# Three gathered columns of each chunk replaced by one-hot matmuls in a two-layer graph kernel

## The edit

The first three columns of every chunk but the first are no longer gathered. For such a column, the sources' numbers modulo 128 and the part of the block number over 8 form a key; the keys of a column are spread to all partitions by a DMA from DRAM. VectorE makes 13 one-hot matrices of 128 x 128 by comparing them with the keys of the nodes (`make_pick`); TensorE multiplies them by 8 blocks of the table each and adds all 13 in one PSUM bank (`select`); VectorE masks the 8 candidates of 64 numbers and sums them into `zs` (`take`). One-hots have two buffers, the PSUM bank `piece` has one. A `take` stands at three places of a chunk, inside the loops of scans, for the chunk after it. Some small tiles move between PSUM banks and SBUF, some semaphores are merged, and the row-by-row fetches take fresh registers for each batch.

```diff
+    BY_PE = 3
+    DEPTH = 8
+    KEYS = -(-NB // DEPTH)
+    NSEL = BY_PE * (NCH - 1)
...
+        pick = [hn[:, 2 * GB * D + k * KEYS * P:2 * GB * D + (k + 1) * KEYS * P].rearrange("p (t e) -> p t e", e=P)
+                for k in range(2)]
...
+        piece = O0[:, 0:DEPTH * F]
+        bg_result = [E0[:, 0:D], O0[:, 0:D]]
...
-                    sp.load(rows_at, stage[0:1, layer, p0:p0 + RB])
+                    rows_at = load_batch(stage[0:1, layer, p0:p0 + RB])
                     for k in range(RB):
-                        at_byte = sp.snap(rows_at[k], min_val=0, max_val=(N - 1) * 4 * width)
+                        at_byte = sp.snap(rows_at[k], donate=True, min_val=0, max_val=(N - 1) * 4 * width)
...
-                for j in range(C - by_others):
+                first = 0 if isinstance(i, int) and i == 0 and s == 0 else BY_PE
+                for j in range(first, C - by_others):
                     gather(zs[s][:, j, :], zu_rows, idx[s][:, j:j + 1], zs_gathered[s])
...
+            def select(c, s, j):
+                k = (BY_PE * s + j) % 2
+                n = BY_PE * c + j
+                pe.wait_ge(pick_made, n + 1)
+                wait(pe, piece_taken, 2 * n)
+                pe.sem_inc(gate, 1)
+                for t in [0] + list(range(KEYS - 1, 0, -1)):
+                    blocks_of_key = slice(t * DEPTH, min((t + 1) * DEPTH, NB))
+                    mm = pe.matmul(piece[:, 0:len(range(NB)[blocks_of_key]) * F], pick[k][:, t, :], zu[:, blocks_of_key, :],
+                                   start=(t == 0), stop=(t == 1))
+                mm.then_inc(piece_made, 1)
...
+            def before_background(i):
+                for j in range(BY_PE):
+                    select(2 * i, 0, j)
+                select(2 * i + 1, 1, 0)
+
+            def after_background(i):
+                for j in range(1, BY_PE):
+                    select(2 * i + 1, 1, j)
...
+            background(0, before_background, after_background)
+            with pe.Fori(NG, NCH // 2 - 1) as i:
+                before_background(i)
+                after_background(i)
+            for j in range(BY_PE):
+                select(NCH - 2, 0, j)
...
+            def make_pick(c, s, j):
+
+                dve.tensor_tensor(pick[(BY_PE * s + j) % 2], want_row[s][:, j, :].unsqueeze(1).broadcast_to([P, KEYS, P]),
+                                  key.unsqueeze(2).broadcast_to([P, KEYS, P]), ALU.is_equal).then_inc(pick_made, 1)
+
+            def take(i, s, j):
+
+                c = 2 * i + s
+                n = BY_PE * c + j
+                of_depth = piece.rearrange("p (b f) -> p b f", f=F)
+                dve.wait_ge(piece_made, n + 1)
+                dve.tensor_tensor(of_depth, of_depth,
+                                  depth_is[:, bass.ds(n * DEPTH, DEPTH)].unsqueeze(2).broadcast_to([P, DEPTH, F]), ALU.mult
+                                  ).then_inc(piece_taken, 1)
+                dve.wait_ge(piece_taken, 2 * n + 1)
+                dve.tensor_reduce(zs[1 - s][:, j, :], piece.rearrange("p (b f) -> p f b", f=F), AX_X, ALU.add
+                                  ).then_inc(piece_taken, 1)
+                if not (isinstance(c, int) and n + 2 >= NSEL):
+                    if j == 0:
+                        dve.wait_ge(rows_loaded[s], 16 * (i + 1) if s == 0 else 16 * (i + 2 + len(ROW_PARTS)))
+                    make_pick(c, s, j)
...
                     for f in range(F):
                         ins = dve.tensor_tensor_scan(zd_full[:, :, f], kp_ps, zd[s][:, :, f], 0.0, ALU.mult, ALU.add)
-                    ins.then_inc(zd_filled, 1)
+                        if f == F - 1:
+                            ins.then_inc(zd_filled, 1)
+                        elif f == 40 and more:
+                            take(i, s, 0)
...
                     for f in range(F):
                         ins = dve.tensor_tensor_scan(row0[s][:, :, f], ex[:, 0, f // R, :], zs[s][:, :, f],
                                                      0.0, ALU.mult, ALU.add)
-                    ins.then_inc(sums_done[s], 1)
+                        if f == F - 1:
+                            ins.then_inc(sums_done[s], 1)
+                        elif f == 2 and more:
+                            take(i, s, 1)
+                        elif f == 58 and more:
+                            take(i, s, 2)
```

More of the change, by code:

```diff
@@ L15 @@
 from contextlib import ExitStack
+from itertools import count
 import concourse.bass as bass
@@ L82, in gnn_kernel @@
     NX = 4
+    BY_PE = 3
+    DEPTH = 8
+    KEYS = -(-NB // DEPTH)
+    NSEL = BY_PE * (NCH - 1)
+    NROWS = NSEL + 2 * BY_PE
+    ROW_PARTS = [(a, min(a + P, NROWS)) for a in range(0, NROWS, P)]
     assert FP * FQ == NF and FQ * FW <= C * F and CA % GC == 0 and NGC % 2 == 1 and C % GC == 2 and NG * GB == NB and NG % NX == 2 and NCH % 4 == 2 and NCH % S1 == 1 and NCH % 2 == 0 and NG < NCH // S1 and 0 < ELAST <= COLS and NF * FW == E
@@ L88, in gnn_kernel @@
     rows0 = nc.dram_tensor("rows0", (EP, ROW), F32, kind="Internal").ap()
+    want_rows = nc.dram_tensor("want_rows", (NROWS, P), F32, kind="Internal").ap()
     x1 = nc.dram_tensor("x1", (NP, D), F32, kind="Internal").ap()
@@ L218, in gnn_kernel @@
         nidx = [sb(f"nidx{s}", [P, GB], I32) for s in range(2)]
+        want_i = sb("want_i", [P, NSEL], I32)
+        want_depth = sb("want_depth", [P, NSEL], I32)
+        want = sb("want", [P, NROWS])
+        want_row = [sb(f"want_row{k}", [P, BY_PE, P]) for k in range(2)]
+        pick = [hn[:, 2 * GB * D + k * KEYS * P:2 * GB * D + (k + 1) * KEYS * P].rearrange("p (t e) -> p t e", e=P)
+                for k in range(2)]
+        depth_is = hn[:, GB * D:GB * D + NSEL * DEPTH]
+        assert NSEL * DEPTH <= GB * D and 2 * KEYS * P <= 2 * GB * D
         zcar0 = sb("zcar0", [P, F])
+        zcar, zhead = (sb(name, [P, F])[:, :] for name in ("zcar", "zhead"))
         scar = sb("scar", [P, F + H])
@@ L243, in gnn_kernel @@
         zd_full = V0[:, 0:C * F].rearrange("p (c f) -> p c f", f=F)
-        at_small = C * F
+        at_ex = C * F
+        at_small = at_ex + 2 * H * C
+        ex = V0[:, at_ex:at_small].rearrange("p (a h c) -> p a h c", a=2, h=H)
+        ex_all = V0[:, at_ex:at_small]
+        ex_diff = V0[:, at_ex + H * C:at_small]
         kp_ps = V0[:, at_small:at_small + C]
         kneg = V0[:, at_small + C:at_small + 2 * C]
[L247 to L250, removed]
+        key = V0[:, at_small + 2 * C:at_small + 2 * C + KEYS]
+        assert at_small + 2 * C + KEYS <= 5 * 512
+        piece = O0[:, 0:DEPTH * F]
+        bg_result = [E0[:, 0:D], O0[:, 0:D]]
         def sums_at(j):
@@ L270, in gnn_kernel @@
         hot_made = sem("hot_made"); hist_made = sem("hist_made"); hist_scanned = sem("hist_scanned")
-        rows_counted = sem("rows_counted"); row_step = sem("row_step"); rows_known = sem("rows_known")
+        rows_counted = sem("rows_counted"); rows_known = sem("rows_known")
         found_rows = sems("found_rows", 2)
@@ L278, in gnn_kernel @@
         zd_filled = sem("zd_filled"); zcar_saved = sem("zcar_saved"); product_done = sem("product_done")
-        kneg_done = sem("kneg_done"); kp_copied = sem("kp_copied"); mcar_done = sem("mcar_done"); max_done = sem("max_done")
+        max_ready = sem("max_ready"); max_done = sem("max_done")
         diff_done = sem("diff_done"); exp_done = sem("exp_done"); exp_sb_done = sem("exp_sb_done"); weights_read = sem("weights_read"); max_stored = sem("max_stored")
-        restart_added = sem("restart_added"); weighted = sem("weighted")
+        restart_added = sem("restart_added"); head_ready = sem("head_ready")
         sums_done = sems("sums_done", 2); scar_saved = sem("scar_saved"); rows0_stored = sems("rows0_stored", 2)
         mend_pe = sem("mend_pe"); mend_dve = sem("mend_dve"); mend_act = sem("mend_act"); mend_dma = sem("mend_dma")
-        zd_begun = sem("zd_begun"); head_made = sem("head_made"); sums_begun = sem("sums_begun")
+        fill_ready = sem("fill_ready"); sums_begun = sem("sums_begun")
         bg_loaded = sems("bg_loaded", 2); bg_turned = sems("bg_turned", 2); bg_copied = sems("bg_copied", 2)
@@ L304, in gnn_kernel @@
         stage_act_loaded = sem("stage_act_loaded"); act_fetched = sem("act_fetched"); zx_act_copied = sem("zx_act_copied")
+        rows_loaded = sems("rows_loaded", 2); pick_made = sem("pick_made"); piece_made = sem("piece_made"); piece_taken = sem("piece_taken")
         DA = 15
@@ L316, in zs_landed @@
         def zs_landed(s, pair, odd):
-            return 16 * (C + (C - s) * odd) + 16 * (2 * (C - s) - s) * pair
+            K = C - BY_PE
+            return 16 * BY_PE * (s == 0) + 16 * (K + (K - s) * odd) + 16 * (2 * (K - s) - s) * pair
         def edge_cols(dram, c):
@@ L420, in _, with load_batch @@
             sp.wait_ge(zcar_loaded, 16)
-            rows_at = [sp.alloc_register(f"row{k}") for k in range(RB)]
+            batch = count()
+            def load_batch(words):
+                at = next(batch)
```

(93 more changed lines are left out.)

## What the kernel has to compute

```python
ZU = jnp.einsum('nd,kdr->knr', Z, U)            # a table of 12500 rows of 4 x 16 = 64 numbers
zs = ZU[:, src, :]                              # one row for each edge's source
zd = ZU[:, dst, :]                              # one row for each edge's destination
logits = (zs * zd).sum(-1) / scale
seg_max = segment_max(logits, dst)
exp_l = jnp.exp(logits - seg_max[:, dst])
alpha = exp_l / (segment_sum(exp_l, dst)[:, dst] + 1e-16)
agg = segment_sum(alpha[..., None] * zs, dst)
# then a dense step, a layer norm, layer 1 and another layer norm
```

## Baseline

| what | value |
|---|---|
| time, median of 3 runs | 4524.81 us (4523.23 to 4529.84) |
| span of the profiled execution | 4527.6 us |
| GpSimd busy | 3300.4 us (73%) |
| VectorE busy | 2281.5 us (50%) |
| TensorE busy (matmul) | 931.8 us (21%) |
| ScalarE busy | 785.6 us (17%) |
| gathers from the table `zu_rows` on GpSimd | 1531, 944 ns each, 1445.2 us |

### One profiled run, no edit

How to read it: one execution, slowest core, us unless ns; L and a number is a source line. 1 busy time by engine, 2 the same in 40 slices (tenths; PEclk the granted TensorE clock), 3 DMA queues, 4 the chain that set the end, 5 groups by cost and what they waited for, 6 DMA issues and landing times. The chain is left out here.

```text
span 4527.6 us, 46280 instructions
## 1 busy us (share of the span) xinstructions
PE 931.8 (21%) x3091; PEld 613.9 (14%) x3091; DVE 2281.5 (50%) x9502; ACT 785.6 (17%) x1441; POOL 3300.4 (73%) x3493
## 2 busy tenths in 40 slices
PE   7301112111112000000293221122222221112027
PEld 7301101001001000000151110011111111001025
DVE  2107656666566666566473444344344344334348
ACT  2001101001001000000052222222222222222125
POOL 6677777777777777777565777777777777777755
PEclk6555555556556555555585555555555555555569
DMA  9803243333333322224284656666666666666769
GB/s 349 316 27 123 87 132 97 97 122 97 98 122 96 109 81 89 81 81 138 70 269 161 223 206 213 241 240 241 240 228 214 229 213 207 219 240 232 256 219 322
DMA packets 347584, 795.44 MB, mean 176 GB/s; under 512 B 94902, under 2 KB 235419, under 8 KB 317796
## 3 DMA queue, kind: packets, MB, share of 16 engines
q1 hardware_dynamic: 164706, 380.87, 23.6%
q0 software_dynamic: 137712, 276.64, 20.2%
q10 hardware_dynamic: 44818, 135.00, 7.7%
HBM read 420.40 MB, written 371.83 MB: 175 GB/s over the span
## 5 line engine op out<-in xcount | busy, mean ns | idle before, releaser
L575 POOL DMA_INDIRECT sb_big<-x,sb_idx x1549 | 1464.6, 946 | 502.8 <-issue 471.8
L575 POOL DMA_INDIRECT sb_big<-zu_rows,sb_idx x1531 | 1445.2, 944 | 478.4 <-issue 466.3
L1466 DVE SCALAR_TENSOR_TENSOR ps_V<-ps_V,sb_keepc,sb_big 128x256 f32<-128x256 f32 x1518 | 747.6, 493 | 132.7 <-ACT sb_big L1053 79.4
L1053 ACT COPY sb_big<-ps_V 128x1024 f32<-128x1024 f32 (+1 forms) x414 | 399.5, 966 | 1288.2 <-DVE ps_V L1466 1285.3
L762 PE MATMUL ps_T<-sb_ident,sb_xg 128*128 128x128 f32 x392 | 114.6, 390 | 2402.6 <-ACT sb_tileT L898 1225.0
L1466 DVE SCALAR_TENSOR_TENSOR ps_V<-ps_E,sb_keepc,sb_big 128x256 f32<-128x256 f32 x46 | 22.7, 492 | 1020.4 <-DMA sb_big<-x,sb_idx 981.0
L762 PEld LDWEIGHTS ps_T<-sb_ident,sb_xg 128*128 128x128 f32 x392 | 72.1, 201 | 2461.0 <-ACT sb_tileT L898 1236.2
L1272 DVE TENSOR_TENSOR_SCAN sb_big<-ps_E,sb_big 128x34 f32<-128x34 f32 x2944 | 355.3, 203 | 1.6
L1220 DVE TENSOR_TENSOR_SCAN ps_V<-ps_V,sb_big 128x34 f32<-128x34 f32 x2944 | 354.6, 206 | 0.0
L1229 DVE TENSOR_TENSOR sb_big<-ps_V,sb_big 128x2176 f32<-128x2176 f32 x46 | 111.4, 2421 | 351.3 <-DMA sb_big<-zu_rows,sb_idx 351.3
L575 POOL DMA_INDIRECT sb_hn<-rows,sb_nidx x196 | 189.5, 967 | 75.3 <-issue 53.6
(11 more groups left out here) (240 smaller groups left out, 1845.7 us busy)
## 6 DMA issues: line engine op xcount, KB each, us to landing
rows<-sb_big SPq DMA_DIRECT2D x46, 3072.0 KB, 10.7
rows<-sb_big SPq DMA_DIRECT2D x46, 1280.0 KB, 13.8
rows<-sb_big ACTq DMA_DIRECT2D x46, 1224.0 KB
z_at_start<-sb_big ACTq DMA_DIRECT2D x46, 1088.0 KB, 8.7
sb_big<-z_at_start SPq DMA_DIRECT2D x46, 1088.0 KB, 5.2
sb_zx<-zu_rows SPq DMA_DIRECT2D x2816, 0.2 KB
sb_big<-x SPq DMA_DIRECT2D x1920, 1.0 KB
sb_xg<-in_x_dram SPq DMA_DIRECT2D x36, 768.0 KB, 6.2
```

What stands on the lines that cost most here:

```text
L575: pool.indirect_dma_start(to, None, table, bass.IndirectOffsetOnAxis(ap=index.bitcast(U32), axis=0), **more).then_inc(done, 16)
L1053: act.copy(slot1[s][:, cols, :], V0[:, first_word:first_word + width].rearrange("p (c f) -> p c f", f=D)).then_inc(col_copied, 1)
L1466: dve.scalar_tensor_tensor(out=sums_at(j), in0=before, scalar=keepc[:, j:j + 1], in1=slot1[s][:, j, :], op0=ALU.mult, op1=ALU.add).then_in ...
```

## Timing with the edit

The edit cost 4.2% of the run time.

The kernel with the change takes 4714.76 us (median of 4 runs, 4705.12 to 4723.94), against 4524.02 us for the kernel before beside it: a ratio of 1.0417, 95% interval 1.0394 to 1.0439. It is slower by 190 us. The profiled execution spans 4713.8 us, 186 us more than the one of before.

The account below looks back on a forecast made before the run. The prediction took GpSimd to bound layer 0's edge stage before the change, and a serial handshake through one result bank to replace the gathers: 23 x 1.5 + 14 x 5, about +105 us, giving 4625 us, range 4470 to 4740.

Parts of the forecast that it names:

- GpSimd bounds the stage, and 135 gathers are worth 169 us: Layer 0's edge stage: GpSimd's gathers, 1.249 us each, run without a hole, so 135 fewer would be worth 169 us.
- strongest way to the other side: Edge stage: TensorE's results ready in time, GpSimd stays the bound, nearly all 169 us saved, 4370 us; chance of faster 0.28.
- VectorE's added work fits under GpSimd's time: Each chunk: VectorE needs 27.3 us without waits, 36.8 with the added work, still under GpSimd's 37.8.
- Two of three gaps are too short for a selection: Between VectorE's masks: 8.6 and 8.4 us of other work against 11.3 us of TensorE; the third gap holds 15.8.
- The background costs about 5 us in a round more: In 14 rounds the background's matmuls, some 12.8 us, stand between two selections and cost about 5 us more.
- 11 us for one at full clock: TensorE: one selection, 13 matmuls with 12.25 times 512 columns, was estimated at 11 us at full clock.
- a clock falling in TensorE's pauses: TensorE between selections: a clock that falls in its pauses would add to the sum; no size given.
- the yardstick: Kernel before: two chunks hold 66.5 gathers on average, taken as 83.1 us; with the change 84.6, 1.5 more.

## Afterwards

### Why the prediction was right, and where its sum was too small

The forecast was slower, 4625 us in a range of 4470 to 4740, from a sum of about 105 us more; it became 190 us more. A selection is the 13 matmuls that pick 128 rows of the table. A round is two chunks; in the first 14 of the 23 rounds TensorE also does the background, matmuls for the dense step, between two selections.

**The main cause.** With one result bank, TensorE's selection and VectorE's mask and sum follow one another and cannot overlap, and VectorE waited 357.8 us for selections in 135 masks. With 12 of the 13 matmuls left out and everything else kept, the kernel took 4365.5 us in place of 4714.8, 349 us less, and VectorE no longer waited. With a second bank and all the work kept it took 4472.5 us. The change thus gains 158 us where the selections cause no wait (4523.3 to 4365.5; the 135 gathers are gone there, and the faster row-by-row fetches are in it) and loses 349 us by the wait: 191 together, where 190 were measured.

**GpSimd bounds the stage, and 135 gathers are worth 169 us: right.** With 12 of the 13 matmuls left out, when no selection made VectorE wait, 158 of those 169 us came out, and GpSimd ran again almost without holes. The prediction's strongest way to the other side, with TensorE's results ready in time, was put at 4370 us; the run in which they were ready in time took 4365.5.

**VectorE's added work fits under GpSimd's time: right.** A chunk without waits took 36.5 us in the run with 12 of the 13 matmuls left out, forecast 36.8 against 37.8 of GpSimd. The margin was thin: stops at the head of VectorE's loop, which the forecast did not have, came to 44.8 us in that run, 1.0 us for a chunk. The mask and the sum took 0.70 and 0.69 us (forecast 0.57 each), the one-hots 1.88 (1.85).

**Two of three gaps are too short for a selection: right.** A selection at full clock took 10.76 us, estimated 11. In rounds without background VectorE waited 2.9 us before the first mask of most chunks, not before the second, and 4.7 before the third, where the forecast had about 2.8 before the first and the third.

**The background costs about 5 us in a round more: near.** Rounds with background lasted 92.4 us, forecast 89.6; in them VectorE waited 5.3 us for the selection that stands behind the background, where it waits for none otherwise.

**The step that failed: "11 us for one at full clock" was used for every selection.** The forecast said that a clock falling in TensorE's pauses would add to its sum, and gave that no price. The gap in which VectorE has the most other work is the one in which TensorE idles 6.5 us; its granted clock falls there from 1.00 to 0.50, and the next selection, the one that VectorE then waits for, takes 12.86 us. That is 2.1 us in each chunk but for the odd ones with background, where the background keeps TensorE busy in that gap: 31 chunks, 65 us. Rounds without background so lasted 88.4 us where 84.6 were forecast. With filler matmuls in that pause the kernel took 4682.8 us, 32 us less, although only 12 of the 30 selections behind a filler ran at full clock throughout. The Trainium skill says the same of the mechanism (TensorE: Matmul & The Clock Gate, Part 1): the throttled state is the default, and activity releases it. The trace agrees: 0.50 at the end of the pause, 1.00 again some 4.2 us into the selection.

Most of the rest of the difference is the yardstick. The forecast took 83.1 us for two chunks of the kernel before, GpSimd's pace; by the starts of the chunks on VectorE they were 82.5 us apart with background and 81.4 without. VectorE had begun late there, as it waited about 20 us in each round for loads of `zd` (276.1 us in all, none after 1570 us), and caught up afterwards. The sum then is 13 x (92.4 - 82.5) + 8 x (88.4 - 81.4) = 185 us. The first and the last round, left out of it, nearly cancel (12 us more, 13 less), and the whole stage grew by 182.5.

| per two chunks, us | before | forecast | after | one matmul of 13 | two banks | filler |
|---|---|---|---|---|---|---|
| with background (13 rounds) | 82.5 | 89.6 | 92.4 | 76.5 | 83.3 | 91.2 |
| without (8 rounds) | 81.4 | 84.6 | 88.4 | 74.4 | 74.3 | 86.6 |

**What stays open.** With two banks, GpSimd is almost without holes and VectorE is busy 95% of the time in the rounds without background (378.6 of 400 us); which of the two binds there was not taken apart. Nor was the background moved to another place. In each of the rounds with it VectorE still waits 5.2 us for the selection behind it, which is part of what holds those rounds at 83.3 us.

### What to carry to other kernels

Work that moves from a saturated engine to two idle ones is not free because both have room on average: list, for each handover, how long the consumer has other work, and compare it with the producer's time, since a single buffer lets them run only in turn. If the producer's time is longer than the shortest gap, a second buffer comes before any tuning of the places; it turned a loss of 4% into a gain of 1% here. And price TensorE's work that comes in bursts with the clock that it will have after the pause, not with the full one.

### What the runs showed that was not expected

Pauses of nearly one length were followed by selections at different clocks. In the kernel with the change the selections after pauses of 1.56 to 1.74 us all took 10.76 us, and the six after 1.90 to 2.15 us took 12.45 us; yet behind the filler 9 of 27 took 10.76 us after 2.1 to 2.3 us. What differs between the nine and the eighteen was not found.

VectorE stood still for 3.0 to 3.5 us at the head of its loop, which covers four chunks, in nine of its ten passes: 29.5 us in all, put down to issue. It cost almost nothing in the kernel with one bank, as two lines of its timeline show:

```profile
1264.40 0.20 DVE L1337 COPY ps_V<-sb_keep 128x34 f32 x1 [3.30 <-issue]
...
1269.82 0.66 DVE L1309 TENSOR_TENSOR ps_O<-ps_O,sb_hn 128x512 f32<-128x512 f32 x1
```

The mask that follows finds its selection ready, where it waits 2.9 us otherwise. (The six slow selections of the paragraph above each stand behind such a late mask.) A stop on an engine that will have to wait anyway disappears in that wait.

And SyncE's row-by-row fetches became faster. In the kernel before, 128 of them were issued in 62.30 us (from 1261.40); in the kernel after, which has fresh registers for each batch and hands them on without a copy, it is 52.71 us:

```profile
1261.40 62.30 SPq L435 DMA_DIRECT2D sb_zx<-zu_rows  x128
...
1265.86 52.71 SPq L465 DMA_DIRECT2D sb_zx<-zu_rows  x128
```

That is 0.41 us for one in place of 0.49; no run changed the registers alone. With one bank SyncE then waited for ScalarE and VectorE, 169.4 and 33.6 us from 700 to 1600 us, so that it had no use for the time gained. What it is worth with two banks was not tried.
